# Two layers of recurrence and feed-forward on eight cores: later weights in spaced pieces, constants ahead of W1, comparisons between gelus, log decay sums first

## The edit

- Phase a, loads: the eleven small constants are issued by SyncE between x's first block and W1, instead of by ScalarE at its start. The loads of x's tiles 6 and 7 move from between W1's pieces 10 and 11 to behind all 16; their statistics on VectorE move from before the last sums of magnitudes to block 0's step 2.
- Phase a, comparisons: ScalarE does four comparisons of W1 (instead of eight) before the first gelu, and the other eight two at a time ahead of steps 0 to 3 (before: four, ahead of steps 0 and 1).
- Phase b: VectorE's slot does the log decay sums first, then the product gs, then the scans; before it was gs, scans, log sums.
- Phase c: the waits of VectorE and ScalarE for all stores of x1 go (the loads of x1 have their own), one wait for the last sums of x1 comes ahead of one later write; the 16 loads of wg1 and wu1 go from one burst at the phase's start to one beside each layer norm from 6 to 21.
- Phase d: the loads of wg2 and wu2 come one every 4 tiles, those of wd one every 3, and those of Wo two every tile.

```diff
--- before.py
+++ after.py
@@ -323,7 +323,7 @@
         return [8 * b + k for k in h if 0 <= b < NB]
 
 
-    def act_load(e):
+    def sp_const(e):
         for o, i in ((bcol[:, 0:8], b_inT), (bcol[:, 8:16], b_aT), (par[:, 0:8], a_parT),
                      (b1s[:], b1c), (gam[:], gam_c), (bet[:], bet_c),
                      (dsk[:], bass.AP(Dsk.tensor, 0, [[0, 128], [1, 8]])), (bz[:], binz),
@@ -398,12 +398,12 @@
 
     def sp_a(e):
         sp_a_load(e, 0, range(4))
+        sp_const(e)
         for j in range(16):
             fg, dc = j // 4, 2 * (j % 4)
-            if j == 10:
-                sp_a_load(e, 1, (2, 3))
             e.dma_start(out=wbp[j][:], in_=W1T[dc * 128:(dc + 2) * 128, fg * 1024:(fg + 1) * 1024].rearrange(
                 "(q i) f -> i q f", q=2)).then_inc(d_wb[j], 16)
+        sp_a_load(e, 1, (2, 3))
         sp_a_load(e, 1, (0, 1))
         for b in range(NB):
             for u in range(16):
@@ -593,8 +593,6 @@
         for j in range(16):
             if 1 <= j <= 8:
                 dve_a_gates(e, 0, j - 1)
-            if j == 13:
-                dve_a_stats(e, 1, (2, 3), 0)
             e.tensor_reduce(acc[:, 2 * j:2 * j + 1], wbig[2 * j], axis=AX.X, op=ALU.add,
                             apply_absolute_value=True)._wait_ge(d_wb[j], 16).then_inc(dve_abs, 1)
         e.wait_ge(dve_abs, 16)
@@ -611,6 +609,7 @@
                     for k in w1_late(u):
                         dve_a_w1(e, k)
                     if u == 2:
+                        dve_a_stats(e, 1, (2, 3), 0)
                         dve_a_stats(e, 1, (0, 1), 2)
                     if u == 3:
                         dve_a_apply(e, 1)
@@ -680,13 +679,13 @@
             e.activation(jnk[j % 2][:], wbig[k], AF.Abs,
                          accum_out=acc[:, k:k + 1], saturate=False)._wait_ge(d_wb[j], 16).then_inc(act_abs, 1)
         e.wait_ge(dve_thr, 2)
-        for k in (k for k in LOW if k < 16):
+        for k in (k for k in LOW if k < 8):
             act_a_lt(e, k)
         for b in range(NB):
             for u in range(16):
                 Q = 8 * (b - 8) + u // 2
                 if b == 0:
-                    for k in (k for k in LOW if k // 4 == 4 + u):
+                    for k in (k for k in LOW if k // 4 == 2 + u):
                         act_a_lt(e, k)
                 if u % 2 == 0 and Q >= -9:
                     act_b_rec(e, Q)
@@ -841,14 +840,10 @@
         pe_b_trans(e, 63)
 
     def dve_b_rec(e, Q):
-        for n in heads_3(Q):
-            b, k = n // 8, n % 8
-            S = sv[b % 2][:, k, :]
-            e.wait_ge(d_sv[k // 4], 16 * (b + 1))
-            e.tensor_mul(S, S, gv[k])._wait_ge(act_r2, 8 * (n // 4) + 5 + n % 4).then_inc(dve_r3, 1)
-            e.tensor_scalar_add(S, S, 1e-7)._wait_ge(dve_r3, 3 * n + 1).then_inc(dve_r3, 1)
-            init = 0.0 if b == 0 else sv[(b - 1) % 2][:, k, 511:512]
-            e.tensor_tensor_scan(S, rd[k][:], S, init, op0=ALU.mult, op1=ALU.add)._wait_ge(dve_r3, 3 * n + 2).then_inc(dve_r3, 1)
+        dve_b_1(e, Q)
+        dve_b_32(e, Q)
+
+    def dve_b_1(e, Q):
         for n in heads_1(Q):
             b, k = n // 8, n % 8
             i = e.tensor_copy(cl[:, 0:2], car[:, k, :])
@@ -860,6 +855,16 @@
                                  op1=ALU.min)._wait_ge(dve_r1, 4 * n + 1).then_inc(dve_r1, 1)
             e.tensor_sub(rd[k][:], cl[:, 1:513], cl[:, 0:512])._wait_ge(dve_r1, 4 * n + 2).then_inc(dve_r1, 1)
             e.tensor_copy(car[:, k, :], cl[:, 512:514]).then_inc(dve_r1, 1)
+
+    def dve_b_32(e, Q):
+        for n in heads_3(Q):
+            b, k = n // 8, n % 8
+            S = sv[b % 2][:, k, :]
+            e.wait_ge(d_sv[k // 4], 16 * (b + 1))
+            e.tensor_mul(S, S, gv[k])._wait_ge(act_r2, 8 * (n // 4) + 5 + n % 4).then_inc(dve_r3, 1)
+            e.tensor_scalar_add(S, S, 1e-7)._wait_ge(dve_r3, 3 * n + 1).then_inc(dve_r3, 1)
+            init = 0.0 if b == 0 else sv[(b - 1) % 2][:, k, 511:512]
+            e.tensor_tensor_scan(S, rd[k][:], S, init, op0=ALU.mult, op1=ALU.add)._wait_ge(dve_r3, 3 * n + 2).then_inc(dve_r3, 1)
         for n in heads_2(Q):
             G = gv[n % 8]
             e.tensor_scalar_min(G, G, 1.0 - 1e-5)._wait_ge(act_r1, 8 * (n // 4) + n % 4 + 1).then_inc(dve_r2, 1)
@@ -871,9 +876,11 @@
 
     def dve_b(e):
         for Q in range(66):
+            if Q < 64:
+                dve_b_1(e, Q)
             dve_b_gs(e, Q - 2)
             if Q < 64:
-                dve_b_rec(e, Q)
+                dve_b_32(e, Q)
             if Q in (60, 61, 62, 63):
                 dve_c_xt(e, Q - 60)
             if Q in (58, 59, 60, 61):
@@ -1012,11 +1019,12 @@
 
     def pool_c_prog(e):
         e.wait_ge(pe_svt, 64)
-        for i in range(8):
-            e.dma_start(out=wg1[i][:], in_=wgT[i * 128:(i + 1) * 128, 0:1536]).then_inc(d_gu, 16)
-            e.dma_start(out=wu1[i][:], in_=wuT[i * 128:(i + 1) * 128, 0:1536]).then_inc(d_gu, 16)
         for n in range(4, NC):
             pool_c_r(e, n)
+            i = n - 6
+            if 0 <= i < 16:
+                w, W = ((wg1, wgT), (wu1, wuT))[i % 2]
+                e.dma_start(out=w[i // 2][:], in_=W[i // 2 * 128:(i // 2 + 1) * 128, 0:1536]).then_inc(d_gu, 16)
 
     def pe_c_trans(e, n):
         e.wait_ge(dve_c, 10 * n + 10)
@@ -1158,8 +1166,6 @@
             if b:
                 e.wait_ge(d_dt, 16 * b)
             else:
-                for j in range(3):
-                    e.wait_ge(d_xo[j], 16 * ((64 - j + 2) // 3))
                 e.wait_ge(pe_svt, 64)
                 e.memset(zer[:], 0.0).then_inc(dve_zer, 1)
             e.tensor_copy(dts[:], psum[small_q[b] % 5][0:8, :])._wait_ge(pe_dt, b + 1).then_inc(dve_dt, 1)
@@ -1190,6 +1196,8 @@
             e.wait_ge(pe_xs, 16 * (b - 1))
         if n == 0:
             e.wait_ge(dve_r3, 3 * 64)
+        if n == 4:
+            e.wait_ge(pool_x, 64)
         e.wait_ge(pe_ub, n + 1)
         for k in range(8):
             i = e.activation(uT[b % 2][:, k, tt * 128:(tt + 1) * 128], psb[0][:, k * 128:(k + 1) * 128], AF.Identity,
@@ -1296,17 +1302,20 @@
         sp_d_fts(e, first_ft(NC), 192)
 
     def pool_d(e):
+
         e.wait_ge(pe_xs, 128)
         e.wait_ge(d_gu, 16 * 16)
-        for i in range(8):
-            e.dma_start(out=wg2[i][:], in_=wgT[i * 128:(i + 1) * 128, 1536:3072]).then_inc(d_gu, 16)
-            e.dma_start(out=wu2[i][:], in_=wuT[i * 128:(i + 1) * 128, 1536:3072]).then_inc(d_gu, 16)
-        e.wait_ge(pe_u, 12 * NB)
+        for i in range(16):
+            w, W = ((wg2, wgT), (wu2, wuT))[i % 2]
+            e.wait_ge(pe_u, 4 * i + 1)
+            e.dma_start(out=w[i // 2][:], in_=W[i // 2 * 128:(i // 2 + 1) * 128, 1536:3072]).then_inc(d_gu, 16)
         for i in range(24):
+            e.wait_ge(pe_u, 12 * NB + 3 * i)
             e.dma_start(out=wd[i][:], in_=wdT[i * 128:(i + 1) * 128, :]).then_inc(d_wd, 16)
         e.wait_ge(pe_st, 64)
         e.wait_ge(dve_stb, 32)
         for i in range(16):
+            e.wait_ge(pe_u, first_ft(NC) + i // 2)
             e.dma_start(out=wo[i][:], in_=Wo[i * 128:(i + 1) * 128, :]).then_inc(d_wo, 16)
 
     def pe_d_prep(e, c):
@@ -1646,7 +1655,6 @@
 
         @block.scalar
         def _(e):
-            act_load(e)
             act_const(e)
             act_a(e)
             act_b(e)
```

## What the kernel has to compute

```python
xn = layernorm(x)
a  = min(exp(-sigmoid(xn@w_a + b_a) * (softplus(a_param) + 1e-3)), 1 - 1e-5)     # block diagonal, 8 heads of 128
p  = maximum(shifted cumprod(a), 1e-7)
s  = p * cumsum((xn * sigmoid(xn@w_in + b_in) * sqrt(max(1 - a*a, 1e-5)) + 1e-7) / p)
g  = silu(gelu(xn @ ternary(W1).T + b1) @ ternary(W2).T + b2)   # ternary(w) = clip(round(w / mean|w|), -1, 1)
x1 = x + s * g
xn = layernorm(x1)
z, xs, B, C, dt = split((layernorm(xn)*gamma + beta) @ W_in + b_in)
s  = xn + (ssm(dt, B, C, xs) + D_skip * xs) * silu(z) @ W_out + b_out     # state 64, 8 heads of 256
g  = (silu(xn @ wg.T/127) * (xn @ wu.T/127)) @ wd.T/127                   # int32 weights, hidden 3072
out = x1 + s * g
```

## Baseline

| | before |
|---|---|
| median of 3 runs | 3038.45 us |
| profiled execution, its own time | 3027.07 us |
| span of the slowest core in it | 3025.5 us |
| spans of the 8 cores | 2997.0 to 3025.5 us |
| TensorE busy | 2858.6 us (94%) |
| VectorE, ScalarE, GpSimd busy | 1613.4, 1087.9, 306.6 us |
| mean DMA rate | 170 GB/s |
| phase a, b, c, d, e begin on TensorE at about | 35, 623, 1151, 1686, 2467 us |

### One profiled run, no edit

How to read it: one execution, slowest core, us unless ns; L and a number is a source line. 1 busy time by engine, 2 the same in 40 slices (tenths; PEclk the granted TensorE clock), 3 DMA queues, 4 the chain that set the end, 5 groups by cost and what they waited for, 6 DMA issues and landing times.

```text
span 3025.5 us, 39874 instructions; the slowest of 8 cores (2997.0 to 3025.5 us)
## 1 busy us (share of the span) xinstructions
PE 2858.6 (94%) x14222; PEld 1337.9 (44%) x14222; DVE 1613.4 (53%) x2806; ACT 1087.9 (36%) x1719; POOL 306.6 (10%) x437
## 2 busy tenths in 40 slices
PE   2499999999989998999999999999999989999999
PEld 1144444444434443444444444444444434444444
DVE  4854476478777752444443565665666523333333
ACT  3555555763345433334344233333333210000000
POOL 1001111013233333000110100001000100000000
PEclk9999999999999999999999999999999999999999
DMA  8478887566667658333334754457644463433432
GB/s 246 130 228 262 268 271 241 180 214 210 207 197 216 216 168 190 108 125 107 114 112 138 169 170 152 140 160 182 186 148 157 119 177 126 142 140 125 155 127 84
DMA packets 250129, 515.06 MB, mean 170 GB/s; under 512 B 21585, under 2 KB 145233, under 8 KB 242642
## 3 DMA queue, kind: packets, MB, share of 16 engines
q1 hardware_dynamic: 212994, 408.88, 41.2%
q0 software_dynamic: 35360, 103.58, 13.5%
q10 hardware_dynamic: 1584, 0.05, 0.0%
HBM read 359.88 MB, written 184.81 MB: 180 GB/s over the span
## 4 chain that ended last, share of the span: by engine, by line
PE 73%; DMA 14%; issue 4%; POOL 3%; ACT 3%; DVE 3%; SPq 0%; POOLq 0%; DVEq 0%; ACTq 0%
PE ps L519 14%; PE ps L1573 11%; PE ps L1369 11%; PE ps L1374 10%; DMA x<-xr 9%; PE ps L1584 7%; PE ps L1080 7%; PE ps L1054 6%; POOL xr L768 2%; DMA gw<-w_a 1%; PE ps L834 1%; PE ps L1331 1%; DMA hg<-hgs 1%; PE ps L1335 1%; DMA wbp<-W1T 1%
## 5 line engine op out<-in xcount | busy, mean ns | idle before, releaser
L519 PE MATMUL ps<-xnT,W1t 128*128 128x512 bf16 x2048 | 463.5, 382 | 21.4 <-ACT hst L705 11.1
L834 PE MATMUL ps<-W2t,h1s 128*128 128x512 fp8e4 x2048 | 457.4, 382 | 0.0
L1573 PE MATMUL ps<-wd,hl 128*128 128x512 bf16 x1536 | 342.0, 379 | 0.0
L519 PEld LDWEIGHTS ps<-xnT,W1t 128*128 128x128 fp8e4 x2048 | 201.2, 98 | 256.2 <-issue 31.9
L834 PEld LDWEIGHTS ps<-W2t,h1s 128*128 128x128 bf16 x2048 | 201.2, 98 | 231.4 <-issue 6.6
L1457 DVE TENSOR_TENSOR hgs<-sg,ps 128x512 bf16<-128x512 bf16 x192 | 131.8, 687 | 310.7 <-PE ps L1374 194.0
L1515 ACT ACTIVATE sg<-ps 128x512 bf16<-128x512 f32 x192 | 111.7, 597 | 443.8 <-PE ps L1369 432.4
L705 ACT ACTIVATE hst<-ps,b1s 128x512 bf16<-128x512 f32 x256 | 173.4, 689 | 191.7 <-PE ps L519 190.3
L1054 PE MATMUL ps<-uT,win 128*128 128x512 bf16 x1024 | 231.6, 385 | 6.5 <-ACT zst L1227 6.5
L1584 PE MATMUL ps<-wo,yl 128*128 128x512 bf16 x1024 | 231.5, 379 | 0.0
L1573 PEld LDWEIGHTS ps<-wd,hl 128*128 128x128 bf16 x1536 | 150.3, 98 | 181.2
(11 more groups left out here) (197 smaller groups left out, 3420.8 us busy)
## 6 DMA issues: line engine op xcount, KB each, us to landing
h<-hst SPq DMA_DIRECT2D x128, 256.0 KB, 4.0
wst<-W2T POOLq DMA_DIRECT2D x64, 512.0 KB, 7.0
h1s<-h SPq DMA_DIRECT2D x32, 1024.0 KB, 7.0
gt<-thx SPq DMA_DIRECT2D x56, 512.0 KB, 4.2
hg<-hgs SPq DMA_DIRECT2D x48, 512.0 KB, 3.6
hl<-hg SPq DMA_DIRECT2D x32, 768.0 KB, 6.3
xt<-x SPq DMA_DIRECT2D x32, 512.0 KB, 6.6
wbp<-W1T SPq DMA_DIRECT2D x16, 1024.0 KB, 25.2
```

The costliest lines, as they stand in the source:

```text
L519: i = e.matmul(psum[fbank(n)][:], W1t[dc][:, ft * 128:(ft + 1) * 128], xnT[b % 2][:, dc, :], start=(dc == 0), stop=(dc == 7))
L834: e.matmul(psum[g % 4][:], H[:, f, :], W2t[f][:, hf * 512:(hf + 1) * 512], start=(f == 0), stop=False)
L1573: t = e.matmul(psum[4 + g % 4][:], hl[i][:, f, :], wd[f][:, sl], start=(f == 0), stop=(f == 23))
```

## Timing with the edit

Run time went down by 1.3%.

The changed kernel takes 0.9868 of the time of the kernel before, 95% interval 0.9839 to 0.9897: about 2999 us against 3038.7, a gain of 1.3% or 40 us. Ratios and medians here leave out executions and cores that were disturbed by a lower granted clock, which leaves four cores of the run with the old slot order, and too few runs for a ratio there and with the x loads moved back.

What follows compares the result with a forecast made beforehand. TensorE, busy 94% of the span, was taken to bound the kernel, so only its waits and slow-clock matmuls could be won. Terms 15 + 7 + 6 + 17 + 11 = 56 us off 3038.45 gave 2982 us, range 2960 to 3014.

Steps and rivals of the forecast that it cites:

- the five terms: Whole kernel: start 15, comparisons 7, recurrence 6, projection 17, gate, up and output weights 11 us; sum 56 us off 3038.45.
- Projection: Phase c, first block: spacing 16 weight loads returns 15.2 us idle and some clock, less layer norms' hold; 17 us gained.
- Start: Phase a: constants first, two x loads last let W1 flow without a gap; 15 us of TensorE's threshold wait gained.
- half of the 30.2 us: Phase a: share taken as won of TensorE's 30.2 us wait for W1's sum of magnitudes; 15 us.
- Comparisons: ScalarE's W1 comparisons, spread out, free banks earlier against 11.1 us of gelu waits; moved statistics take some back; 7 us.
- Recurrence: Phase b: log sums first fill VectorE's waits for TensorE; 6 us gained of 7.2 for gs and similar for sv.
- The adverse case: Phase b: log sums wait for gates' transfer, holding VectorE 4.5 us in each of 32 slots; 144 us lost, 3126 us.
- Gate and up weights: Spacing the gate and up weight loads: 4 us gained.
- the 7 us at the end: Output weights spaced, against 8.3 us waiting for hgs, then slow matmuls; 7 us, since loads still come in one stretch.

## Review

### Why it came out 1.3% faster, and not 1.8%

**The main cause.** The change gains 40 us (ratio 0.9868, 0.9839 to 0.9897) above all because the 16 loads of wg1 and wu1, the first half of the gate and up weights, no longer come in one burst at the start of the projection phase. With that burst alone put back the phase lasts 534.5 us instead of 516.4 (median of the cores; 534.0 before the change), and the ratio goes back to 0.9947, a loss of 24 us. Beside the burst a store of z took 19 to 22 us and a load of x 18 to 20 us, without it 3.6 and 4.9 us. TensorE stood behind both, and the first block went from 85.8 us with a granted clock of 0.88 to 63.2 us at 1.00. The Trainium skill, "DMA: Bandwidth & Descriptors", section "Issuing engines are not separate DMA queues", says that transfers issued by SyncE and by GpSimd run on the same 16 DMA engines and interleave; the rows agree, since the burst was GpSimd's and the late stores and loads SyncE's.

The forecast was 2982 us, 56 us off the time before, with 2960 to 3014 as its range; the ratio puts the time at about 2999. It lies inside the range, but partly by luck: of the five terms one came as forecast and one as two thirds of its size, one gave nothing, one had the wrong sign, and of the last a large part came from loads that the forecast had not counted. Point by point:

- **Projection, 17 us forecast for spacing the burst: 17.6 measured.** It was read rightly, from the idle share and the clock of the first block, and putting the burst back isolates it. The first block alone gained 22 us, and the fourth, beside which spaced loads now run, lost 5 (75.8 us, before 71.0), so that the close match is in part chance. The stores of xs that the forecast named were never late (2.0 us to land); the loads of x were. The dropped waits for x1's stores add nothing that shows.
- **Start, 15 us forecast for issuing the constants first and two loads of x last: 10.1 measured** (threshold's sum at 84.7 us, before 94.8). The mechanism was right, the term too large: "half of the 30.2 us" was a guess where the bytes could have been counted. In both kernels 261 GB/s up to 94.8 us make 24.7 MB; at the 291 GB/s of transfers without a gap these take 85 us, and the sum came at 84.7. Of the two moves the constants did most: with the two loads of x put back among W1's pieces, and the constants left ahead, the sum came at 87.5 us. The queue then stands 13 us instead of 31, and the ten pieces already issued cover that.
- **Comparisons, 7 us forecast for spreading them between gelus: nothing.** From the threshold to the W2 phase takes 526.6 us, before 526.2, and 527.3 with the comparisons put back. The failed step is that banks freed earlier shorten the stretch. TensorE's wait for gelus did fall, from 11.1 to 4.5 us (slowest core of each), but TensorE then met the next block's gates sooner: its wait behind xnT, ScalarE's copy of that block's normalized x, rose from 3.2 to 7.4 us, and 1.7 us for the gates came in new, so that all its waits in this stretch sum to 25.1 us against 24.6 before. One cause of the later gates is that their stores go out in the same microsecond as 2 MB of W2 loads: with these loads held back the wait behind xnT was 2.7 us. The stretch still took 526.5 us, as a wait of 3.8 us for the next block's transposes came in. Another part is VectorE: the statistics of the two moved tiles make its work from the threshold to the last conversion of W1 2.9 us longer (67.6 us, before 64.7). What sets the length of the stretch was not isolated.
- **Recurrence, 6 us gained forecast for the log sums first: 13.4 us lost** in the profiled executions (532.6 us, before 519.2), and 7 to 13 by the five kernels that keep the new order (527 to 533 us). The failed step is "log sums first fill time in which VectorE waits for TensorE": the log sums themselves wait, for the load of the gates, 26 to 42 us in total on the eight cores, where they waited 0 to 1.6 us before. The product gs, which frees TensorE's bank of transposed state, stands behind them and comes late. With only gs moved back ahead of them the phase took 523.3 us, and TensorE's wait for gs fell from 12.6-19.3 to 2.3-4.0 us. That explains 3 to 9 us of the loss; the rest is within the scatter of single executions. In time this run was at 0.9855 (0.984 to 0.987), not told apart from 0.9868. The adverse case that the forecast named, log sums that wait for the gates' transfer, is this one, but its price, 4.5 us in each of 32 slots or 144 us, was far too large: VectorE's wait came in 6 to 9 places a core, 26 to 42 us, and TensorE, with four banks of results ahead, felt only a part.
- **Gate and up weights 4 us and output weights 7 us forecast: 8.2 measured together** in this phase (770.4 us, before 778.6; 768 to 771 in every run that keeps the spacing); no run isolated it. At its start, where the second half of the gate and up weights loads, TensorE's wait behind sg, ScalarE's silu of the gate, hardly changed (3.2 to 3.5 us before, 2.5 to 5.4 after). What went was a wait of 4.2 to 7.8 us in the middle, beside the burst of the 24 down weights wd, which the forecast did not count; every run that spaces wd is without it on all cores. The failed step is the 7 us at the end: the wait for hgs, the staged product of gate and up, only went from a median of 7.1 to 6.2 us. The output weights, two for each tile of 3.45 us, still come in one stretch of 25 us (2384.7 to 2409.9 us), and an hg store stands behind six other loads in SyncE's queue, as it did before. These waits make up about 6 of the 8.2 us; where the other 2 come from is not shown.

The forecasts by stage were off by 4.9, 7.4, 19.4 and 2.8 us on the high side and by 0.6 on the low side; the recurrence, with its sign wrong, is the largest. The stages account for 22 us between two profiled executions where the timed ratio gives 40; the profiled execution of before is the fastest of its runs, and the difference can't be given to a stage.

### What to carry to other kernels

Space a later phase's weights over the phase that precedes them, and look for the burst not at its own wait but at the store beside it whose landing time jumps (here from 3.6 to about 20 us). Before putting an operation first in an in-order engine's slot, ask what that operation waits for: it lends its wait to everything behind it, and an operation that other engines wait for belongs ahead of it. A stage whose length the DMA engines set can be shortened by filling their idle share or by moving bytes out of it, so count its bytes at the rate that the trace shows before pricing a better order.

### What the runs showed of the hardware

With the two loads of x put back among W1's pieces and the constants ahead, a stop of 13 us in SyncE's issuing (10 pieces of 1 MB already issued) left no gap in the transfers: their share stayed at 1.00 over 85 us. In the kernel before, a stop of 31 us behind the same 10 pieces did: the share was 0.51 between 40 and 63 us. The eleven small constants, issued at 1 to 8.6 us on ScalarE's queue beside W1, were ready at 31.4 us; ahead of W1 on SyncE's queue, issued at 3 to 12.2 us, they were ready at 17.35 us. Order and queue changed together here, and no run separates them. The Trainium skill, "DMA: Bandwidth & Descriptors", section "Queues, rings and completion order", says that each DMA engine takes turns between the queues that have work, a whole packet at a time; the later landing beside W1's pieces fits that, but no run shows the turns.
